# Loading the next batch's raw weights in mid-batch, and new units for turns and casts, in a fused attention and FFN kernel

### What is the reference?

```python
# x (16, 256, 512), mask (16, 512), Wq, Wk, Wv (256, 256); C = 256, T = 512, 16 heads of 16
Q, K, V = (proj(Wq), proj(Wk), proj(Wv))               # einsum 'oc,bct->bto', heads split
att = einsum('bhqd,bhkd->bhqk', Q, K) * 0.25 + b[0]
att = softmax(att * m + (1.0 - m) * -1e30)
y = einsum('bhqk,bhkd->bhqd', att, V)                  # back to (16, 256, 512)

def ternary_quant(w):                                  # w_gate_up (4096, 512), w_proj (512, 2048)
    w = w.astype(bfloat16); w_g = w.reshape(-1, 64)
    scale = clip(mean(abs(w_g), -1), 1e-08)
    w_hat = clip(round(w_g / scale), -1, 1) * scale
    return w + (w_hat - w)

gate, up = split(y @ ternary_quant(w_gate_up).T)
h = silu(gate) * up
out = x + rms_norm(h) @ ternary_quant(w_proj).T
```

### What does the change do?

The raw load of the next batch moves on SyncE: it now stands behind the load of the third group's maxima and ahead of the loads of the next batch's q and k parts for groups 2 and 3, behind a new wait for all nine casts of the current batch (`w_cast`). The turns get other units (the turn of the last group's maxima 3 to 1, the q and k projections 5, 7, 13, 15 to 5, 9, 11, 13, the first v projection 17 to 15, the maxima of group 1 20 to 16, the first y transpose 21 to 19), and so do the casts, two sums and the comparisons; the first cast stays at unit 4 and the last at unit 25.

```diff
-TURNS = {3: ("max", -1), 5: ("qk", 0), 7: ("qk", 1), 10: ("max", 0), 13: ("qk", 2), 15: ("qk", 3), 17: ("v",
-         0), 20: ("max", 1), 21: ("y", 0), 22: ("y", 1), 23: ("y", 2), 24: ("max", 2), 25: ("y", 3),
+TURNS = {1: ("max", -1), 5: ("qk", 0), 9: ("qk", 1), 10: ("max", 0), 11: ("qk", 2), 13: ("qk", 3), 15: ("v",
+         0), 16: ("max", 1), 19: ("y", 0), 22: ("y", 1), 23: ("y", 2), 24: ("max", 2), 25: ("y", 3),
          27: ("v", 1)}
...
-SKIP_AFTER = (5, 7, 13, 15, 17)
+SKIP_AFTER = (5, 9, 11, 13, 15)
...
-        CAST_AT = [4, 5, 6, 11, 12, 15, 16, 19, 25]
-        SUM_AT = [12, 16, 26]
-        COMPARE_AT = [17, 19, 30]
+        CAST_AT = [4, 8, 9, 11, 13, 14, 21, 22, 25]
+        SUM_AT = [11, 15, 26]
+        COMPARE_AT = [15, 21, 29]
...
                 load_max(group + 2, par, 2)
                 if not last:
+                    wait(sp, w_cast, 3 * CHUNKS * (batch + 1), sp_passed)
+                    load_w(batch + 1)
                     load_qkx(batch + 1, 1 - par, 2)
                     load_qkx(batch + 1, 1 - par, 3)
...
                 sp.dma_start(wp_d.rearrange("(n r) (q d) -> n (r q) d", n=NB, d=T)[batch], wq2[:, 2, :]).then_inc(w_out, 16)
-                if not last:
-                    load_w(batch + 1)
```

### Where does the old version spend its time?

How to read it: one execution, slowest core, us unless ns; L and a number is a source line. 1 busy time by engine, 2 the same in 40 slices (tenths; PEclk the granted TensorE clock), 3 DMA queues, 4 the chain that set the end, 5 groups by cost and what they waited for, 6 DMA issues and landing times. The chain is left out here.

```text
span 1842.2 us, 30180 instructions
## 1 busy us (share of the span) xinstructions
PE 1662.9 (90%) x8524; PEld 1020.7 (55%) x8524; DVE 986.4 (54%) x1709; ACT 1008.7 (55%) x1965; POOL 604.9 (33%) x594
## 2 busy tenths in 40 slices
PE   2788988988998898998889879999999999999997
PEld 2333433433443343343344327888888888888886
DVE  1667767866876786696678734222323232323242
ACT  2376766776776676676677665333333333333332
POOL 2234324324433432442343122323333333323221
PEclk7699989988998998898899899999999999999999
DMA  4444344344334434433442233002020110101010
GB/s 139 116 137 132 96 120 146 90 127 136 111 111 132 137 93 133 140 105 111 138 131 82 74 124 115 23 1 69 2 68 29 39 46 23 46 23 46 0 46 23
DMA packets 108255, 159.34 MB, mean 86 GB/s; under 512 B 14576, under 2 KB 46064, under 8 KB 108176
## 3 DMA queue, kind: packets, MB, share of 16 engines
q1 hardware_dynamic: 108176, 158.49, 28.6%
HBM read 100.43 MB, written 56.69 MB: 85 GB/s over the span
## 5 line engine op out<-in xcount | busy, mean ns | idle before, releaser
L604 DVE TENSOR_REDUCE neg_max<-ring 128x1 f32<-128x512 f32 x1024 | 654.7, 683 | 299.0 <-PE ring L788 295.9
L508 ACT ACTIVATE probs<-ring 128x512 f32<-128x512 f32 x1024 | 554.9, 602 | 164.9 <-PE ring L761 161.9
L988 POOL TENSOR_TENSOR ssq<-ssq,sq 128x512 f32<-128x512 f32 x120 | 168.0, 1400 | 451.6 <-ACT sq L1036 451.6
L1064 DVE TENSOR_TENSOR h<-up_ps,silu 128x512 f32<-128x512 f32 x128 | 88.5, 691 | 412.6 <-PE up_ps L1133 341.7
L798 PE MATMUL av_ps<-probs,vx 128*32 128x512 f32 x2048 | 295.4, 651 | 0.8 <-ACT probs L508 0.8
L788 PE MATMUL ring<-qk_even 50*128 50x512 f32 x512 | 203.2, 477 | 41.1 <-DMA qk_even<-parts_d 32.1
L761 PE MATMUL ring<-qk_odd 52*128 52x512 f32 x512 | 179.4, 470 | 58.2 <-ACT probs L508 49.0
L761 PE MATMUL ring<-qk_even 52*128 52x512 f32 x512 | 190.1, 483 | 41.7 <-ACT probs L508 34.4
L1034 ACT ACTIVATE hh<-h 128x512 fp32r<-128x512 f32 x128 | 80.9, 632 | 255.1 <-DVE h L1064 255.1
L788 PE MATMUL ring<-qk_odd 50*128 50x512 f32 x512 | 209.9, 477 | 9.3 <-ACT probs L508 7.1
L406 POOL TENSOR_TENSOR parts<-qk_f,parts 128x512 fp32r<-128x512 f32 x64 | 82.3, 1285 | 405.3 <-ACT parts L482 405.2
(11 more groups left out here) (91 smaller groups left out, 2226.2 us busy)
## 6 DMA issues: line engine op xcount, KB each, us to landing
parts_d<-parts SPq DMA_DIRECT2D x128, 256.0 KB
qk_even<-parts_d SPq DMA_DIRECT2D x128, 128.0 KB
qk_odd<-parts_d SPq DMA_DIRECT2D x128, 128.0 KB
xs<-in_x_dram SPq DMA_DIRECT2D x16, 512.0 KB, 3.5
qk_even<-parts_d SPq DMA_DIRECT2D x128, 64.0 KB
wf<-in_L_ffn_w_gate_up_dram SPq DMA_DIRECT2D x32, 256.0 KB, 2.8
qk_odd<-parts_d SPq DMA_DIRECT2D x128, 64.0 KB
y_d<-y_s SPq DMA_DIRECT2D x16, 512.0 KB, 3.0
```

The costliest lines, as they stand in the source:

```text
L508: act.activation(probs[:, k, 2 * half + odd, :], bank[:, :], ACT.Exp).then_inc(exp_done, 1)
L604: dve.tensor_reduce(out=neg_max[:, par, c:c + 1], in_=bank[:, :], axis=AX.X, op=ALU.max, negate=True).then_inc(max_done, 1)
L988: pool.tensor_tensor(ssq[:, par, :], ssq[:, par, :], sq[:, f % 2, :], ALU.add).then_inc(ssq_done, 1)
L1064: dve.tensor_tensor(h[:, f % 2, :], up_ps[f % 2][:, :], silu[:, f % 2, :], ALU.mult).then_inc(h_done, 1)
```

### How long did it take before?

| What | Value |
|---|---|
| Time, median of 3 | 1838.96 us |
| Profiled execution | 1844.02 us, span 1842.2 us |
| Mean granted TensorE clock of the profiled run | 0.933 of full speed |
| PE busy | 1662.9 us (90%) |
| DVE busy | 986.4 us (54%) |
| ACT busy | 1008.7 us (55%) |
| POOL busy | 604.9 us (33%) |
| DMA | 159.34 MB, mean 86 GB/s |

### What did the forecast say?

TensorE was taken to set the attention's pace. Full recovery, 15 x (6.36 + 3.2) = 143 us, would give about 1696 us; less a tenth, about 129 us off gave 1710 us, range 1680 to 1765 in 8 cases of 10.

### Did it help?

Run time went down by 6.1%.

| | before | after |
|---|---|---|
| median | 1842.24 us (1834.06 to 1852.38, 4 runs) | 1731.78 us (1725.37 to 1734.07, 4 runs) |
| profiled span | 1842.2 us | 1723.6 us |

The ratio after to before is 0.9392, 95% interval 0.9336 to 0.9449: faster by some 110 us. The forecast was 1710 us.

A forecast was written before the change was run, and what follows sets the result against it.

The forecast's parts named there:

- The main cause: At unit 4 ScalarE's first cast waits about 6.8 us for raw weights, holding up exponentials and TensorE; the earlier load ends it.
- turns and casts only change places: In the whole change: it removes no work, and the new units of turns and casts were given no gain.
- where the prediction had ten: Raw load issued around unit 26, behind the last cast, some ten units ahead of its first use.
- TensorE's pause: Once per batch, behind the first cast at unit 4, TensorE stands still for 6.36 us; taken for 15 batches.
- The clock's term: In the 10 us after the pause the granted clock is 0.58, a loss of 3.2 us a batch.
- full recovery: Pause and slow clock gone in all 15 batches: 15 x (6.36 + 3.2) = 143 us, giving about 1696 us.
- the tenth that it took off for what remains: TensorE's small waits for exponentials and maxima stay or lengthen, FFN untouched: gain cut to about 129 us.
- The rival: q and k loads for groups 2 and 3 land late for the next batch's step 2: about 1870 us; slower, chance 0.03.

### Why was the prediction right in direction and short on size?

- **The main cause was named rightly, and only in half.** The prediction said that ScalarE's first cast, waiting for the raw weights, held up the exponentials behind it and so TensorE, and that the earlier load would end that. It did: the wait falls from 101.8 us in 15 pauses to none. Two runs show that this wait was the larger part of the loss: with the load moved alone the kernel took 1764.86 us against 1841.79 before, and with the load left where it was and the first casts put at unit 10 and later it took 1764.4 us. Either brings some 77 of the 110 us.
- **The step "turns and casts only change places" failed.** SyncE issues its DMAs one by one, some 29 us without a break in each batch, and the stretch begins with the load of group 1's maxima, which waits for their turn, the place among TensorE's units at which they are transposed. With the turn at unit 16 and not 20 the list starts 22.3 us ahead of the batch and not 17.5, and what keeps its place in it goes out some 5 us earlier. With the new units alone, the load still at the end of the batch, the raw load left 4.9 us after the batch start instead of 9.7 us, and the kernel took 1751.97 us. With the load moved and this one turn moved it took 1739.14 us, against 1731.78 for the whole change; with the whole change but this turn at 20 it took 1795.7 us. So the main cause of the 110 us is this: data that in-order engines needed early in a batch were issued late in SyncE's in-order list. The load went forward within the list, and the list went forward in the batch. The first alone brings 77 us, and the new units alone, which do the second, bring 90 us; the two overlap, since both bring the raw weights sooner. The load alone leaves the next wait in the list: TensorE stands 31.6 us for the last group's maxima, issued 11.5 us into the batch. The Trainium skill's page "DMA: Bandwidth & Descriptors" (section "Anatomy of one DMA — SWDGE (gpsimd) path") says that the DMA engines do not wait on semaphores, and that any such wait is taken on the issuing sequencer before dispatch. SyncE's timeline agrees: the last load of the list, issued right behind the one ahead of it before and after, went from 11.2 to 6.6 us into the batch when the first one moved. The order in the list also set when the raw load left: 12.7 us ahead of its first cast (614.52 to 627.23 us), which is some seven units of 1.8 us (an estimate from a batch of 58 us and 32 units), where the prediction had ten.
- **The term that was mis-sized is TensorE's pause.** The prediction took one batch's 6.36 us for all 15, 95 us. The batches differ: TensorE's waits for exponentials from 550 to 1000 us, where seven of them lie, add up to 37.0 us before the change, at most 5.3 us a batch. One of the shorter pauses, in the trace of the kernel before:

```profile
643.60 0.79 PE L761 MATMUL ring<-qk_even 52*128 52x512 f32 x1 [3.57 <-ACT probs L508]
```

- The pauses at this place add up to 71.5 us in 15 batches (0.64 to 7.16 us). Idle time fell by 66 us in the steady part of the attention. The clock's term, 3.2 us a batch or 48 us, agrees with what was measured: busy time fell by 49 us. That is partly luck, as it is a net figure. The prediction counted only the slow clock behind the casts, and the clock was also low in the 12 to 15 us behind each of the six loop turns (next point): there it cost 18.8 us before and 27.3 us after, an estimate from each stretch's length and granted clock. By it the end of the slow clock behind the casts was worth some 57 us, 3.8 us a batch, and the loop turns took back 8.5 us. Idle and busy time together give 115 us in the traces, where the prediction had 143 us for full recovery; the tenth that it took off for what remains was too little.
- **What kept the gain from being larger.** In every second batch a short pause at the batch start got longer. The engines' programs hold two batches to a turn of the loop, and the pause comes where the loop turns. In the trace after, TensorE waits 1.72 and 1.16 us there, and the clock falls (stretches about and behind the boundary at 563 us):

```profile
560.00:565.00 5.00, 2.12 (x15) 0.59 (x14) 2.68 (x5) 2.21 (x5) 3.59 (x4) 0.96 0.83 176
565.00:570.00 5.00, 5.00 (x20) 2.37 (x20) 2.41 (x4) 3.71 (x9) 2.15 (x4) 0.50 0.57 190
570.00:575.00 5.00, 5.00 (x18) 2.05 (x17) 2.65 (x5) 2.58 (x5) 0.00 (x0) 0.51 0.46 159
```

- Ten microseconds at 0.50, the 1.2 GHz level, cost 5 us, so that this boundary loses some 8 us. Before, TensorE's pauses at the boundary at 630 us were 0.77 and 1.03 us, and the 12.6 us from there on ran at 0.86 on average, which lost 1.8 us more. Putting the turn of the last maxima back to unit 3 changed nothing (1735.44 us), so the pause isn't that turn's.
- **The rival did not come.** The feared late landing of the q and k parts, behind the new wait and the 768 KB, does not show: over the steady part of the attention after the change TensorE has no wait that a DMA ended.

### What carries over to other kernels?

Where one engine issues nearly all DMAs, read its queue as a list with a length in time: find the wait at which its unbroken stretch begins, and ask what the last entries hold up. Moving a load forward in the list helps that load only; starting the list sooner helps everything in it, and taking away one wait shows the next entry that is late. And before multiplying a pause by the number of batches, look at it in several of them: here it ran from 0.64 to 7.16 us.

### What did the runs show of the hardware?

ScalarE's pause where the loop turns grows with the DMA traffic at that moment. Two of the kernels, the five microseconds about the boundary in the stretch view (DMA share last but one) and the first exponential behind it; first the kernel before:

```profile
625.00:630.00 5.00, 4.27 (x28) 1.48 (x20) 4.79 (x9) 2.18 (x6) 3.19 (x3) 1.00 0.56 153
629.40 0.60 ACT L508 ACTIVATE probs<-ring 128x512 f32<-128x512 f32 x1 [2.19 <-PE ring L761]
```

then the one after:

```profile
674.50:679.50 5.00, 2.79 (x17) 1.13 (x16) 3.75 (x7) 1.04 (x3) 3.56 (x4) 1.00 0.98 198
679.26 0.60 ACT L508 ACTIVATE probs<-ring 128x512 f32<-128x512 f32 x1 [3.96 <-issue]
```

At a share of 0.56 it is 2.19 us, at 0.98 it is 3.96 us, and with the turn of the last maxima at unit 3 it was 5.09 us at 1.08 (a packet counts in full where it starts, so a share can pass 1). The six loop turns of each trace give 2.17 to 2.27 us, 2.60 to 3.96 us and 4.28 to 5.86 us. "issue" says that the engine waited for nothing that the profile shows; at 629.40 us the profile names TensorE. Traffic without a loop turn makes no such pause. Ahead of the batch start at 621.30 us in the kernel after, where the loop doesn't turn, the share is 0.98 too, and the exponential there starts with no idle time before it:

```profile
616.00:621.00 5.00, 4.87 (x32) 2.28 (x24) 4.62 (x9) 4.38 (x11) 1.73 (x2) 1.00 0.98 252
620.82 0.60 ACT L508 ACTIVATE probs<-ring 128x512 f32<-128x512 f32 x1
```

The Trainium skill's page "Runtime: NRT & Kernel Launch" (section "Instruction fetch mechanics") says that a taken branch out of the fetched window makes the engine wait for a DMA of the target page. These traces agree with that as far as the place and the growth with the traffic go; no run took the branch away or the traffic alone, so this cause is argued and not shown.
